# An attention block's output turns moved two steps apart, its normalising product moved to GpSimd

**Profiler page.** One profiled execution on the slowest core, in us unless ns is written; L12 is line 12 of the kernel. 1 busy time (PEld: TensorE's weight loads), 2 busy tenths in 40 slices (PEclk: granted clock), 3 DMA queues, 4 the chain that ended last, 5 costly groups with the idle time before them and its releaser, 6 DMA issues.

```text
span 457.3 us, 8387 instructions
## 1 busy us (share of the span) xinstructions
PE 420.0 (92%) x2470; PEld 127.2 (28%) x2470; DVE 361.8 (79%) x465; ACT 328.3 (72%) x674; POOL 30.3 (7%) x95
## 2 busy tenths in 40 slices
PE   7776889999999999999999999999999999999996
PEld 6421311222222222122222222222222223344442
DVE  5777798889898989989898989999899945344433
ACT  1623347888888889889887988888898889833332
POOL 2014200320000000000000000000000000000000
PEclk9956659999999999999999999999999999999999
DMA  5294080002000100100020011002000060032220
GB/s 152 71 271 100 0 278 0 0 4 55 16 18 20 49 18 2 52 13 18 0 52 18 13 32 33 18 0 52 13 18 2 25 254 23 25 92 69 69 70 23
DMA packets 25578, 23.28 MB, mean 51 GB/s; under 512 B 3778, under 2 KB 22724, under 8 KB 25428
## 3 DMA queue, kind: packets, MB, share of 16 engines
q1 hardware_dynamic: 25120, 22.81, 17.2%
q10 hardware_dynamic: 436, 0.20, 0.2%
HBM read 14.30 MB, written 7.36 MB: 47 GB/s over the span
## 4 chain that ended last, share of the span: by engine, by line
PE 59%; DVE 16%; issue 13%; ACT 7%; DMA 2%; POOL 1%; DVEq 1%; ACTq 0%; SPq 0%; POOLq 0%
PE ps L1003 19%; DVE negmax L776 14%; PE ps L951 13%; PE ps L971 8%; PE ps L1031 6%; PE ps L1038 6%; ACT probs L580 6%; PE ps L911 2%; DMA w_nat<-in_L_attn_w_v_dram 1%; PE ps L1023 1%; DMA k_buf<-k_rows 1%; DVE o_rec L782 1%; PE ps L916 1%; POOL resid L457 0%; PE ps L1015 0%
## 5 line engine op out<-in xcount | busy, mean ns | idle before, releaser
L776 DVE TENSOR_REDUCE negmax<-ps 128x1 f32<-128x1024 f32 x256 | 301.1, 1218 | 31.7 <-PE ps L951 29.7
L580 ACT ACTIVATE probs<-ps 128x512 f32<-128x512 f32 x512 | 270.4, 604 | 49.1 <-PE ps L971 46.7
L951 PE MATMUL ps<-k_buf,q_buf 48*128 48x512 bf16 x512 | 154.6, 401 | 18.5 <-DVE negmax L776 14.4
L971 PE MATMUL ps<-q_buf,k_buf 50*128 50x512 bf16 x512 | 164.0, 388 | 5.0 <-ACT probs L580 1.3
L1003 PE MATMUL ps<-probs,v_st 128*9 128x512 f32 x1024 | 134.7, 598 | 0.0
L951 PEld LDWEIGHTS ps<-k_buf,q_buf 48*128 48x128 bf16 x512 | 35.4, 95 | 158.9 <-DVE negmax L776 112.4
L971 PEld LDWEIGHTS ps<-q_buf,k_buf 50*128 50x128 bf16 x512 | 38.9, 93 | 58.1 <-ACT probs L580 49.7
L803 DVE TENSOR_TENSOR probs<-probs,gate_b 128x512 f32<-128x512 f32 x32 | 22.1, 692 | 34.2 <-ACT probs L558 34.2
L558 ACT ACTIVATE probs<-ps 128x512 f32<-128x512 f32 x32 | 19.1, 596 | 33.8 <-PE ps L1031 33.7
L1031 PE MATMUL ps<-h_t,w_sb 128*128 128x512 f32 x64 | 32.7, 596 | 0.2 <-ACT probs L580 0.2
L1038 PE MATMUL ps<-probs,w_sb 128*128 128x512 f32 x64 | 32.4, 592 | 0.0
(11 more groups left out here) (97 smaller groups left out, 156.8 us busy)
## 6 DMA issues: line engine op xcount, KB each, us to landing
w_sb<-in_L_ffn_w_dram SPq DMA_DIRECT2D x16, 256.0 KB, 2.8
q_buf<-q_rows SPq DMA_DIRECT2D x32, 96.0 KB, 2.1
k_buf<-k_rows SPq DMA_DIRECT2D x16, 192.0 KB, 3.3
gate_b<-gate_rows SPq DMA_DIRECT2D x1, 2048.0 KB, 7.1
q_rows<-split SPq DMA_DIRECT2D x3, 384.0 KB, 3.4
v_st<-v_all SPq DMA_DIRECT2D x8, 144.0 KB, 2.2
x_sb<-in_L_attn_x_dram SPq DMA_DIRECT2D x4, 256.0 KB, 4.8
q_buf<-mrow_sb SPq DMA_DIRECT2D x64, 2.0 KB
```

The costliest lines, as they stand in the source:

```text
L580: ac.activation(probs[:, kt % PRING, col_head(i, q, p), :], ps[:, ring_bank(i, q, "exp", p), :], ACT.Exp, scale=SCALE).then_inc(s["exp_don ...
L776: v.tensor_reduce(negmax[:, pair, par, t:t + 1], row_scores[m % 2].rearrange("p a k -> p (a k)"), AX.X, ALU.max, negate=True).then_inc(s[" ...
L951: mm = pe.matmul(row_scores[m % 2][:, a, :], q_buf[buf][rows, pair, t * P:(t + 1) * P], k_buf[buf // 2][rows, pair, a * 512:(a + 1) * 512] ...
L971: pe.matmul(ps[:, ring_bank(i, q, "exp", p), :], k_buf[buf // 2][rows, pair, kt * P:(kt + 1) * P], q_buf[buf][rows, pair, :], start=True, ...
```

**Starting point.**

| | before |
|---|---|
| time, median of 3 runs | 458.89 us (457.25 to 459.85) |
| profiled execution: its time, its span | 459.19 us, 457.3 us |
| TensorE matmul busy | 420.0 us (92%) |
| VectorE busy | 361.8 us (79%) |
| ScalarE busy | 328.3 us (72%) |
| GpSimd busy | 30.3 us (7%) |
| mean granted TensorE clock | 0.959 of full speed |

**Computes.**

```python
h = _layernorm(x) * (1 + ca) + sa
q, k, v = h @ w_q.T, h @ w_k.T, h @ w_v.T          # 16 heads of 8
scores  = einsum('bqhd,bkhd->bhqk', q, k) * 8 ** -0.5
weights = softmax(scores, axis=-1)
out     = einsum('bhqk,bkhd->bqhd', weights, v)
x = x + ga * (out.reshape(B, S, 128) @ w_o.T)
...
x = x + gb * experts(_layernorm(x) * (1 + cb) + sb)
```

**Patch.** The first half of the output is turned and copied in the second step of a pass and the second half in the sixth (before: first and second). The reciprocal moves from the third to the eighth step and stays on VectorE; the product with it moves to GpSimd, behind that step's split of the maxima. The last three passes keep the steps of before (first, second, third), with the product on GpSimd there too. In the unrolled last four passes, the banks of the ring are handed out by age from the second of these passes on.

```diff
@@ -202,12 +202,26 @@
         TAIL_RING = (0, 1, 4, 5, 7)
         LAST_OUT = {(3 * KT, "out", 0): 4, (3 * KT + 1, "out", 1): 2}
 
+        def out_step(q, last, h):
+
+            return h if last and q >= KT else 1 + 4 * h
+
+        def turned_out(i, q, h):
+
+            at = out_step(q, type(i) is int and i > 0, h)
+            return start_of(i, q - at, 0) if q >= 0 and q % KT == at else None
+
+        def normalised_out(i, q):
+
+            at = 2 if type(i) is int and i > 0 and q >= KT else 7
+            return start_of(i, q - at, 0) if q >= 0 and q % KT == at else None
+
         def ring_order(q, last):
 
             exps = [(q, "exp", p) for p in range(QH) if not last or q + LEAD_COL < STEPS]
             maxima = [(q, "max", pair) for pair, lead in ((0, LEAD_MA), (1, LEAD_MB))
                       if (q + lead) % KT == 0 and (not last or q + lead < STEPS)]
-            return exps[:2] + maxima + exps[2:] + [(q, "out", h) for h in range(2) if q % KT == h]
+            return exps[:2] + maxima + exps[2:] + [(q, "out", h) for h in range(2) if q % KT == out_step(q, last, h)]
 
         def ring_tables():
 
@@ -222,10 +236,11 @@
                 age = {at: n for n, at in enumerate(holder)}
                 for q in range(STEPS):
                     for item in ring_order(q, last):
-                        at = bank[item]
-                        if last and q >= TAIL:
-                            at = LAST_OUT.get(item, min(TAIL_RING, key=lambda n: age.get(n, -1)))
+                        if last and q >= KT:
+                            at = LAST_OUT.get(item, min(TAIL_RING if q >= TAIL else RING, key=lambda n: age.get(n, -1)))
                             bank_last[item] = at
+                        else:
+                            at = bank[item]
                         past[last][item] = holder.get(at)
                         holder[at] = item
                         age[at] = q * 16 + len(age) + ring_order(q, last).index(item)
@@ -464,6 +479,13 @@
                 pool.tensor_tensor(split[:, chunk, is_k, 2, :], resid[:, n % 4, :], split[:, chunk, is_k, 1, :],
                                    ALU.subtract).then_inc(s["part_low2"], 1)
 
+            def normalise(u_next, b, quad, half):
+
+                pool.wait_ge(s["o_rec_made"], u_next)
+                pool.tensor_tensor(heads[:, b, half, :, bass.ds(quad * QH * HD, QH * HD)].rearrange("p t (j d) -> p t j d", j=QH), o_raw[:, :, :, 0:HD],
+                                   o_rec[:, :, :].rearrange("p t (j o) -> p t j o", o=1).to_broadcast([P, CT, QH, HD]),
+                                   ALU.mult).then_inc(s["o_made"], 1)
+
             def split_max(v_next, pair):
 
                 pool.wait_ge(s["max_done"], 2 + MT * (v_next - 1) + (pair + 1) * MT // 2)
@@ -478,6 +500,9 @@
                     split_max(stream(i, q, LEAD_MA)[0] + 1, 0)
                 if start_of(i, q, LEAD_MB):
                     split_max(stream(i, q, LEAD_MB)[0] + 1, 1)
+                if normalised_out(i, q):
+                    u, t, _ = normalised_out(i, q)
+                    normalise(u + 1, i // 2, i % 2 * 2 + t // 2, t % 2)
                 piece, n = PIECES.get(q - 2, (None, 0))
                 if piece == "proj":
                     low2(n)
@@ -586,8 +611,8 @@
                     if p == 1 and start_of(i, q, LEAD_ACC):
                         copy_acc(stream(i, q, LEAD_ACC)[0] + 1)
                 for h in range(2):
-                    if start_of(i, q - h, 0):
-                        copy_out(i, q, stream(i, q - h, 0)[0] + 1, h)
+                    if turned_out(i, q, h):
+                        copy_out(i, q, turned_out(i, q, h)[0] + 1, h)
                 piece, n = PIECES.get(q, (None, 0))
                 if piece == "turn":
                     modulate(n)
@@ -776,14 +801,12 @@
                 v.tensor_reduce(negmax[:, pair, par, t:t + 1], row_scores[m % 2].rearrange("p a k -> p (a k)"),
                                 AX.X, ALU.max, negate=True).then_inc(s["max_done"], 1)
 
-            def normalise(u_next, b, quad, half):
+            def invert(u_next):
 
                 v.wait_ge(s["o_copied"], 2 * u_next)
+                if type(u_next) is not int or u_next > 1:
+                    v.wait_ge(s["o_made"], u_next - 1)
                 v.reciprocal(o_rec[:, :, :], o_raw[:, :, :, HD]).then_inc(s["o_rec_made"], 1)
-                v.wait_ge(s["o_rec_made"], u_next)
-                v.tensor_tensor(heads[:, b, half, :, bass.ds(quad * QH * HD, QH * HD)].rearrange("p t (j d) -> p t j d", j=QH), o_raw[:, :, :, 0:HD],
-                                o_rec[:, :, :].rearrange("p t (j o) -> p t j o", o=1).to_broadcast([P, CT, QH, HD]),
-                                ALU.mult).then_inc(s["o_made"], 1)
 
             def copy_heads(n):
                 v.wait_ge(s["hd_turned"], n + 1)
@@ -832,9 +855,8 @@
                 if now:
                     for m in range(2 * now[2], 2 * now[2] + 2):
                         row_max(now[0] + 1, m)
-                if start_of(i, q - 2, 0):
-                    u, t, _ = stream(i, q - 2, 0)
-                    normalise(u + 1, i // 2, i % 2 * 2 + t // 2, t % 2)
+                if normalised_out(i, q):
+                    invert(normalised_out(i, q)[0] + 1)
                 piece, n = tail_piece(i, q)
                 if piece == "turn":
                     copy_heads(n)
@@ -1059,8 +1081,8 @@
                     if p == 1 and start_of(i, q, LEAD_MB):
                         turn_max(i, q, stream(i, q, LEAD_MB)[0] + 1, 1)
                 for h in range(2):
-                    if start_of(i, q - h, 0):
-                        turn_out(i, q, stream(i, q - h, 0)[0] + 1, h)
+                    if turned_out(i, q, h):
+                        turn_out(i, q, turned_out(i, q, h)[0] + 1, h)
                 piece, n = PIECES.get(q, (None, 0))
                 if piece == "turn":
                     turn_xn(n)
```

**Outcome.** New time over old: 0.9849, so faster.

The kernel took 451.13 us (median of 4 runs, 451.09 to 451.73) against 459.24 us before (4 runs, 457.25 to 459.85): a ratio of 0.9849, with a 95% interval of 0.9825 to 0.9874. In later sessions the kernel before had medians of 457.52 us (13 runs) and 457.44 us (7 runs), so the gain is better put at 6 to 8 us.

The account below looks back on a forecast made before the run. VectorE's maxima were taken to bound each of 16 attention passes; a gain of 0.30 us a pass made 4.8 us, less a few tenths costed back, so 458.9 us became 454.4 us, range 449.5 to 459.5 us.

Parts of the forecast that it names:

- VectorE paces the pass: Attention loop: VectorE's maxima bound each pass; sixteen make 18.85 us, the other 1.97 us of 20.82 us stand in its rows.
- The half turns would go on costing 0.5 us each: Half turns of the output on TensorE: each expected still to cost VectorE about 0.5 us after the change.
- The product's removal: Product and its wait leave VectorE in each attention pass: 0.46 us a pass, 0.30 us taken as the net gain.
- the turn of the maxima in the fourth step might show a wait of 0.25 us: Fourth step of a pass: a turn hidden by 0.71 us on VectorE may now show its own 0.25 us wait.
- The 0.46 us, meant as the upper bound: Upper end of the gain, 0.21 to 0.46 us a pass, with the reciprocal left on VectorE at about 0.25 us.
- The reciprocal in the eighth step was to swallow part of the wait of 0.25 us there: Eighth step on VectorE: the moved reciprocal can swallow part of the 0.25 us wait behind the turn of the maxima.
- GpSimd would hold nobody up behind a split: Product on GpSimd behind a split, two steps before the next output copy needs it: should hold nobody up.
- The last product ahead of the output projection: End of the attention loop: the last product, in front of the output projection, costs back a few tenths.
- The forecast of slower: Sixth to eighth steps delay TensorE, adding a 0.51 us wait: 0.30 us lost a pass, 463.7 us; slower by over 0.5%: 0.14.

**Why the prediction was right, and where its size was off.**

The kernel became faster, from 459.24 to 451.13 us where 454.4 us had been predicted, because the product of the normalising, and the wait for the reciprocal ahead of it, left VectorE, the engine that paces each pass: the stretch from the reciprocal's start to the next maximum fell from 0.68 us on average to 0.16 us, and a pass from 20.79 to 20.27 us. With the product alone put back on VectorE the kernel took 459.20 us, against 457.52 us for the kernel before in the same session: nothing gained. With the half turns alone put back it took 450.84 us: nothing lost.

- VectorE paces the pass, and a pass is 16 maxima, three waits (one behind each half turn, one behind the turn of the maxima in the eighth step) and one stretch of normalising. This held: with the waits and the stretch of the changed kernel, 18.85 + 1.27 + 0.16 = 20.28 us against the measured 20.27 us.
- The half turns would go on costing 0.5 us each wherever they stand. This held: 0.51 us twice in the changed kernel, and twice with the half turns alone put back.
- The product's removal was put at 0.46 us a pass and then cut to 0.30 us, since the turn of the maxima in the fourth step might show a wait of 0.25 us that the stretch had hidden. This is the step that failed. No such wait came: eight maxima in a row, 9.53 us, run through the fourth step of the changed kernel without one. The 0.46 us, meant as the upper bound, was too small as well: it left the reciprocal its length of 0.25 us, but the next maximum starts 0.16 us after the reciprocal's start. A pass gave back 0.52 us, so twelve passes alone gave 6.2 us where 4.8 us had been taken for 16.
- The reciprocal in the eighth step was to swallow part of the wait of 0.25 us there. It did not: the wait stands ahead of the reciprocal and is 0.25 us in both kernels.
- GpSimd would hold nobody up behind a split. This held, and it is what the choice of step is good for. With the half turns and the reciprocal in their old steps and the product on GpSimd in the third step, ahead of the split of the fourth, the kernel took 465.22 us; one step later, behind that split, 452.01 us. The Trainium skill says in "PSUM — Partial Sum Buffer", section Engine vs sequencer instructions, that GpSimd's queue is strictly first in, first out and that matmuls start and complete in program order. By that rule a late reciprocal stops a ready split, and the turn that waits for the split stops the row products behind it; the trace of the kernel that took 465.22 us agrees, with 0.76 us of waiting at the turn and the next row product 0.15 us behind its start.
- The last product ahead of the output projection would cost a few tenths. It did not: from ScalarE's last copy of the turned maxima to the end both kernels take 84.6 us.
- The forecast of slower, a TensorE behind through the sixth, seventh and eighth step with one more wait of 0.51 us, did not happen: the waits behind the half turn of the sixth step and the turn of the eighth were 0.51 and 0.25 us, as in the kernel before, and none was added.
- About 1.7 us of the difference between the two profiled spans stand ahead of the first copy of the turned maxima, where the program was not changed, and were in no term of the sum. Three turns of weights at 8 us took 421 ns each before and 273 ns after. Over the profiles of the seven kernels (these two and five variants) the two go together: where the turns took 272 to 273 ns, in three of them, the first copy of the maxima starts between 41.2 and 41.8 us, and where they took 417 to 421 ns, in the other four, between 43.1 and 43.5 us. The kernel before alone spread from 456.14 to 459.81 us over 13 runs. Which start a run gets was not settled, so this part of the difference is luck and not the change.

The Trainium skill says in "GPSIMD Engine Reference", section Engine selection, that elementwise work belongs on VectorE, GpSimd being about twice as slow with two inputs. Here the product took 408 ns on GpSimd and 291 ns on VectorE, 1.4 times and not twice, and the slower engine still made the faster kernel, since it idled and VectorE paces the pass.

**What to carry to other kernels.**

Where one engine paces a loop, a small instruction on it costs its length and the wait for its operand; an idle engine may take it, even at a slower rate. Look then at what stands behind it in that engine's order: a ready instruction that others wait for has to come first. If the work has to stay on the pacing engine, put it just ahead of a wait that the engine has anyway: with only the step changed, reciprocal and product together in the eighth step, ahead of the first half turn, the kernel took 453.29 us against 457.52 us.

**What had not been expected.**

- The same step for the same product was good or bad by its neighbours. On VectorE in the eighth step it took 453.29 us with the half turns in the first and second step and 459.20 us with them in the second and sixth. In the first of these two traces one wait of 0.51 us is gone, in the second both are there. Where the half turn follows at once, TensorE does it in time in which it would wait for VectorE; where it comes a step later, TensorE has already waited for VectorE ahead of it (0.67 to 1.02 us in four passes, at the second row product of the first step), and the half turn holds VectorE up as before.
- The eighth step's turn of the maxima costs VectorE 0.25 us in every kernel, whatever stands there, while the fourth step's turn costs nothing, with or without the normalising beside it, unless its split is late. The copy of the accumulator on ScalarE, in the step ahead of the eighth, is one difference that the program shows; moving it was not tried, so the cause is open.
